# A causal mask moved partly into operand rows, and steps of an attention kernel's split moved in the order of three engines

## The chip, the cores and the metric

The kernel runs on one core of a Trainium2 chip. The metric is the device time of one execution in microseconds. A profiled execution is a further run, with its own time.

## The reference

The input is `x`, 16 sequences of 256 tokens with 128 features, in float32. Layer 0 is causal attention with 16 heads of width 8, then a residual and a layer norm. Layer 1 is a second block: layer norm, attention with the same heads but no mask, a residual, layer norm, a gate that sends each token to one of 8 experts (the argmax of the logits), the expert's two-layer MLP of width 512, a residual and a layer norm.

```python
scores = jnp.einsum('bhqd,bhkd->bhqk', q, k) / jnp.sqrt(jnp.float32(HD))
causal = jnp.triu(jnp.ones((s, s), dtype=bool), k=1)
scores = jnp.where(causal, -jnp.inf, scores)
attn = jax.nn.softmax(scores, axis=-1)
...
idx = jnp.argmax(logits, axis=-1)
mid = jax.nn.relu(jnp.einsum('th,ehf->etf', hn2, w1) + b1[:, None, :])
y = jnp.einsum('etf,efh->eth', mid, w2) + b2[:, None, :]
moe = y[idx, jnp.arange(hn2.shape[0])]
```

## The kernel before

**Jobs and slots.** A job is one sequence in one layer: jobs 0 to 15 are layer 0, jobs 16 to 31 layer 1. All engines run through slots n = -4 to 33. Slot n holds the exponentials of job n, and beside them the earlier steps of jobs n+1 to n+4 and the later ones of n-1 to n-3. A slot has two halves (`hf` 0 and 1) of units u = 0 to 7; a half job is eight heads. In a half, job n's exponential units for heads `hf` go with the maximum units of the other eight heads: job n+1 in the first half, job n+2 in the second. Layer 0 has 6 units per half job, layer 1 has 8. The order on each engine is written out by hand: `step` says at which unit of which half each function stands, and each engine takes its instructions strictly in that order. Each waits on semaphores for the others.

**Split.** q and k are split into three bfloat16 parts, so that bfloat16 products give the float32 scores. TensorE turns x (`turn_x`) and makes q and k (`score_qk`) in the bank `ps_x`. ScalarE makes the first part (`first_qk`), VectorE the remainder (`rest_qk`, tile `rest`), ScalarE the second part (`second_qk`), GpSimd the third (`third_qk`, the line `parts<-rest,parts`). SyncE writes the parts to DRAM (`store_parts`) and reads them back as operands (`load_ops`) into `qk_ops`, one of four buffers: 64 rows for each half job, 48 of them pairs of parts, rows 61 to 63 the parts of the row maximum (`load_max`). The rows between are 0 in q and 1 in k.

**Maximum and exponential.** A maximum unit multiplies rows 0 to 60 of q and k into a bank of `ps_max` (two banks, by turns), and in layer 0 adds the mask by products of `shifted_b` and `causal_g`, whose 64 rows are one half of the block's queries. VectorE reduces the bank to `negmax` (`reduce_unit`). Unit u can start only when unit u-2 is reduced. A unit of layer 0 with u < 4 has 2 heads x 256 keys, units 4 and 5 have 4 heads x 128 keys (the square block). GpSimd splits the maximum (`split_max`), TensorE turns it (`turn_max`), ScalarE copies it (`copy_max`), SyncE loads it as three more rows. The exponential units multiply all 64 rows into `ps_exp`, transposed, and ScalarE takes the exponential into `probs`; GpSimd zeroes what is masked (`mask_unit`, only layer 0). The maximum and the exponential products of a unit use different halves of TensorE's rows and run beside each other. `probs_v` multiplies with v in float32 into `ps_acc`; `copy_acc`, `turn_o`, `invert_denominators`, `scale_o`, `turn_oo`, `copy_ooT`, `project` and `add_residual` finish the attention; `y_statistics` to `normalise_y` (two instructions into `yn`) the layer norm.

**Gate.** In layer 1 `turn_hn`, `gate` and `route` give `onehot_b`. `rank` counts with products of triangular ones how many tokens go to each expert ahead of a token. `place` has three steps on VectorE: `at` is count plus base; `at` times `onehot_b`, and the base is moved on; the sum over experts is the row to which `scatter_rows` sends the token. After the slots come 39 tiles of 128 tokens for the experts.

## Time and profile before

| | us |
|---|---|
| median of 3 runs | 633.47 (630.85 to 633.98) |
| the profiled execution | 634.07 |
| its span in the trace | 632.0 |
| granted clock of TensorE over it, as a share of 2.4 GHz | 0.963 |
| slots until the last residual sum of the attention | 0 to 517 |
| experts to the end | 527 to 632 |

The 1.5 us between the time and the span lie outside the profiled instructions. An engine's busy time counts an instruction from its start to its end, latency included, so that TensorE's products, which overlap, fill more time than their columns take. "Idle before, releaser" is the time for which an engine stood still before an instruction, and what ended it; "issue" is idle time that ended with nothing that the profile shows.

### The profile page before, as it was taken

To read this page: it belongs to the slowest core of one execution; us is meant where nothing else is said; L and a number is where in the kernel's file an instruction comes from. 1 tells how busy PE (TensorE), PEld (TensorE's weight loads), DVE (VectorE), ACT (ScalarE), POOL (GpSimd) and SP (SyncE) were. 2 spreads that over 40 slices of the span, in tenths; PEclk is the share of its full clock that TensorE was granted. 3 is DMA by queue.
4 is the path that set the end of the run, shared out by engine and by line. 5 is a ranking of instruction groups with operands and counts; after the bars stand their busy time and mean duration, and the time that the engine had idled before them with its cause. 6 is when DMAs were issued, how large, how long until landed. Compare 5 with 4: busy or idle time off the path is not lost.

```text
span 632.0 us, 18823 instructions
## 1 busy us (share of the span) xinstructions
PE 558.7 (88%) x6051; PEld 334.4 (53%) x6052; DVE 481.1 (76%) x1368; ACT 422.8 (67%) x974; POOL 401.7 (64%) x878
## 2 busy tenths in 40 slices
PE   6999999999999998978999998899988961999992
PEld 3455555555555554434444444444444431999992
DVE  5577787777787788678899999999998444577772
ACT  2156666766666666567888788888877740888881
POOL 4245777777777887634566666666665553478783
PEclk9999999999999999789999999999999985899996
DMA  4878896656444565245455555555551104333320
GB/s 120 130 158 171 178 206 131 121 109 138 107 103 105 126 115 125 72 77 104 96 113 113 117 118 120 115 115 114 109 109 45 54 17 135 94 93 95 85 62 13
DMA packets 76642, 68.42 MB, mean 108 GB/s; under 512 B 10980, under 2 KB 67719, under 8 KB 76560
## 3 DMA queue, kind: packets, MB, share of 16 engines
q1 hardware_dynamic: 67632, 55.73, 42.4%
q10 hardware_dynamic: 6144, 5.27, 3.2%
q0 software_dynamic: 2784, 6.37, 3.0%
q8 instruction: 47, 0.77, 0.6%
q14 instruction: 35, 0.29, 0.2%
HBM read 44.26 MB, written 22.74 MB: 106 GB/s over the span
## 4 chain that ended last, share of the span: by engine, by line
PE 59%; DVE 19%; issue 9%; DMA 6%; ACT 3%; SPq 1%; POOL 0%; DVEq 0%; ACTq 0%; POOLq 0%
PE ps_max L500 12%; DVE negmax L984 10%; PE ps_acc L569 9%; PE ps_max L507 5%; PE ps_max L776 4%; PE ps_x L619 4%; PE ps_acc L788 3%; PE ps_acc L643 3%; PE ps_mv L590 3%; DMA parts_dram<-parts 3%; DMA qk_ops<-parts_dram 2%; PE ps_exp L538 2%; PE ps_exp L681 2%; PE ps_acc L629 2%; PE ps_exp L776 2%
## 5 line engine op out<-in xcount | busy, mean ns | idle before, releaser
L984 DVE TENSOR_REDUCE negmax<-ps_max 128x2 f32<-128x512 f32 (+1 forms) x448 | 299.5, 681 | 85.0 <-PE ps_max L507 56.0
L814 ACT ACTIVATE probs<-ps_exp 128x512 f32<-128x512 f32 x448 | 256.6, 595 | 91.6 <-PE ps_exp L538 85.3
L500 PE MATMUL ps_max<-qk_ops 61*128 61x256 bf16 (+1 forms) x1024 | 166.4, 261 | 32.1 <-DVE negmax L984 20.4
L538 PE MATMUL ps_exp<-qk_ops 64*128 64x256 bf16 (+1 forms) x1024 | 162.1, 262 | 0.9 <-ACT probs L814 0.6
L569 PE MATMUL ps_acc<-probs,v_aug 128*32 128x256 f32 (+1 forms) x2048 | 126.0, 363 | 1.1 <-POOL probs L1317 0.9
L500 PEld LDWEIGHTS ps_max<-qk_ops 61*128 61x128 bf16 x1024 | 60.7, 94 | 114.8 <-DVE negmax L984 50.7
L1317 POOL TENSOR_SCALAR_AFFINE_SELECT probs<-probs 128x256 f32<-128x256 f32 (+1 forms) x192 | 90.0, 483 | 37.3 <-ACT probs L814 36.2
L569 PEld LDWEIGHTS ps_acc<-probs,v_aug 128*32 128x32 f32 x2048 | 53.5, 110 | 53.6 <-issue 21.5
L507 PE MATMUL ps_max<-causal_g,shifted_b 64*128 64x256 bf16 (+2 forms) x384 | 72.9, 269 | 0.0
L538 PEld LDWEIGHTS ps_exp<-qk_ops 64*128 64x128 bf16 x1024 | 61.3, 94 | 5.5 <-ACT probs L814 4.0
L1330 POOL CAST m_parts<-negmax 128x16 bf16<-128x16 f32 x64 | 12.5, 195 | 65.0 <-DVE negmax L984 65.0
L1512 POOL DMA_INDIRECT out_dram<-zout,tokens x39 | 39.6, 1014 | 18.8 <-issue 11.3
L1409 POOL DMA_INDIRECT rows_dram<-rows,slot_u x32 | 33.2, 1038 | 24.7 <-DVE slot_u L1139 19.8
L619 PE MATMUL ps_x<-xT,w_in 128*128 128x256 f32 x128 | 42.8, 421 | 1.1 <-DMA w_in<-in_L_attn_Wk_dram 0.6
L1342 POOL TENSOR_TENSOR parts<-rest,parts 128x512 bf16<-128x512 f32 x32 | 37.0, 1156 | 6.6 <-ACT parts L862 6.6
L507 PEld LDWEIGHTS ps_max<-causal_g,shifted_b 64*128 64x128 bf16 x384 | 33.9, 95 | 2.9
L870 ACT ACTIVATE oT<-ps_acc 128x256 f32<-128x256 f32 x64 | 24.6, 385 | 16.0 <-PE ps_acc L569 16.0
L862 ACT ACTIVATE parts<-rest 128x512 bf16<-128x512 f32 x32 | 20.1, 627 | 21.2 <-DVE rest L993 17.7
L776 PE MATMUL ps_max<-tT,wt 128*128 128x128 f32 x208 | 30.5, 292 | 1.5 <-issue 0.9
L1349 POOL TENSOR_TENSOR xb<-xres,bo_all 128x256 f32<-128x256 f32 x32 | 23.2, 724 | 12.6 <-DVE y L1050 7.2
L936 ACT ACTIVATE midT<-ps_max,wt 128x128 f32<-128x128 f32 x104 | 29.6, 367 | 2.4 <-PE ps_max L776 1.8
L1248 DVE COPY wt<-w_all 128x644 f32 x39 | 19.7, 504 | 14.3 <-issue 9.1
(142 smaller groups left out, 942.2 us busy)
## 6 DMA issues: line engine op xcount, KB each, us to landing
parts_dram<-parts SPq DMA_DIRECT2D x32, 384.0 KB, 4.1
qk_ops<-parts_dram SPq DMA_DIRECT2D x64, 192.0 KB
qk_ops<-parts_dram SPq DMA_DIRECT2D x64, 128.0 KB
trow<-rows_dram SPq DMA_DIRECT2D x39, 130.0 KB, 2.1
qk_ops<-parts_dram SPq DMA_DIRECT2D x64, 64.0 KB
x_dram<-yn SPq DMA_DIRECT2D x16, 131.0 KB, 5.9
xin<-x_dram SPq DMA_DIRECT2D x16, 131.0 KB, 2.3
xin<-in_L_attn_x_dram SPq DMA_DIRECT2D x16, 128.0 KB, 2.7
```

What stands on the lines that cost most here:

```text
L500: last = nc.tensor.matmul(bank[:, a * nk:(a + 1) * nk], q_ops[at:at + MAX_ROWS, r, h, blk * P:(blk + 1) * P], k_ops[at:at + MAX_ROWS, r, h ...
L507: last = nc.tensor.matmul(cols, shifted_b[at:at + ROWS_G, (1 - lo) * ROWS_G:(1 - lo) * ROWS_G + P], mask, start=False, stop=(a == n_parts ...
L538: last = nc.tensor.matmul(bank[:, w * nq:(w + 1) * nq], k_ops[at:end, r, h, kb * P:(kb + 1) * P], q_ops[at:end, r, h, q0:S], start=(w == 0 ...
L569: last = nc.tensor.matmul(ps_acc[hf][32 * w:32 * w + 32, q0:S], v_aug[:, p, kb, h, :], rhs, start=(g == 0), stop=(g == 3), skip_group_chec ...
L619: last = nc.tensor.matmul(ps_x[:, t * S:(t + 1) * S], w_in[:, layer_of(k), t], xT[:, k % AHEAD], start=True, stop=True, skip_group_check=True)
L776: last = nc.tensor.matmul(bank[:, c * P:(c + 1) * P], wt[:, t % 3, c * P:(c + 1) * P], tT[:, t % 3], start=True, stop=True, skip_group_che ...
L814: nc.scalar.activation(probs[:, hf, u], ps_exp[u % 2][:], ACT.Exp, scale=SCALE).then_inc(exp_done, 1)
L984: nc.vector.tensor_reduce(dst, src, AX.X, ALU.max, negate=True).then_inc(max_reduced, 1)
L1317: nc.gpsimd.affine_select(out=v, in_=v, compare_op=ALU.is_ge, fill=zero_fill, base=0, pattern=pattern, channel_multiplier=-1).then_inc(mas ...
L1342: nc.gpsimd.tensor_tensor(parts[:, p, 2:4], rest[:], parts[:, p, 1:5:3], ALU.subtract).then_inc(qk_split, 1)
L1409: nc.gpsimd.indirect_dma_start(out=rows_dram, out_offset=bass.IndirectOffsetOnAxis(ap=slot_u[:, p, blk:blk + 1], axis=0), in_=rows[:, p, b ...
L1512: nc.gpsimd.indirect_dma_start(out=out_rows, out_offset=bass.IndirectOffsetOnAxis(ap=tokens[:, t % 6], axis=0), in_=zout[:, r], in_offset= ...
```

## The change

The mask of layer 0. Within each 128 x 128 block on the diagonal, the 64 x 64 square of the first 64 queries and the last 64 keys is masked in full. Two operand rows (48 and 49 of each half) now hold it: -3e38 for the queries, 1 for the keys, with one row for each diagonal block. GpSimd makes them in `block_mask`, SyncE loads them into the four buffers in the first slots and clears the rows in q when layer 1 takes the buffers over. The first mask product of a unit then has 64 columns per head instead of 128, as the second has.

The split. `rest_qk` and `normalise_y` move on VectorE from unit 5 of the second half to units 0 and 1 of the next slot's first half, `second_qk` on ScalarE from unit 6 of the second half to unit 1 of the next first half, `third_qk` on GpSimd from unit 1 to unit 2.

The placement. `rank` uses bank `ps_acc[0]` in place of `ps_x`, with the waits that go with it. The product of `at` and `onehot_b` moves from VectorE to GpSimd (`mask_places`), the last step of `place` from unit 3 to unit 4, `scatter_rows` from unit 3 to unit 5.

```diff
+MASK_AT = 6 * HD
...
+def at_slot(n):
+    return n // 2, n % 2, n
...
+        block_mask = sb("block_mask", [2, 3, S], BF16)
...
-        MASK_STEPS = 9
+        MASK_STEPS = 16
...
+            def load_block_masks(r):
+                for hf in range(2):
+                    at = hf * ROWS_G + MASK_AT
+                    for t in range(2):
+                        sp.dma_start(qk_ops[at:at + 2, r, t], block_mask[:, t].unsqueeze(1).to_broadcast([2, HH, S])).then_inc(mask_in[r], 16)
+            def clear_block_masks(r):
+                for hf in range(2):
+                    at = hf * ROWS_G + MASK_AT
+                    sp.dma_start(q_ops[at:at + 2, r], block_mask[:, 2].unsqueeze(1).to_broadcast([2, HH, S])).then_inc(mask_in[r], 16)
...
+            hold(sp, consts_ready, MASK_STEPS)
+            hold(sp, zeros_ready, 2)
+            load_block_masks(0)
...
                     load_ops(i, par, n, 2, 1)
+                    if 1 <= n + 2 < AHEAD:
+                        load_block_masks(n + 2)
+                    if B <= n + 2 < B + AHEAD:
+                        clear_block_masks((n + 2) % AHEAD)
...
+                    if k < AHEAD:
+                        pe.wait_ge(mask_in[k], 16 * 4)
+                    if B <= k < B + AHEAD:
+                        pe.wait_ge(mask_in[k % AHEAD], 16 * 6)
...
-                    cols = bank[:].rearrange("p (a s) -> p a s", a=nh)[:, :, nk - P + lo * ROWS_G:nk]
-                    mask = causal_g[at:at + ROWS_G, 0:P - lo * ROWS_G].unsqueeze(1).to_broadcast([ROWS_G, nh, P - lo * ROWS_G])
+                    to = nk - P + lo * ROWS_G
+                    cols = bank[:].rearrange("p (a s) -> p a s", a=nh)[:, :, to:to + ROWS_G]
+                    mask = causal_g[at:at + ROWS_G, 0:ROWS_G].unsqueeze(1).to_broadcast([ROWS_G, nh, ROWS_G])
...
                         if hf == 0:
                             pe.wait_ge(o_ready, 2 * job - 1)
+                            if k - 3 >= B:
+                                pe.wait_ge(base_moved, job - 2 - B)
...
-                    pe.wait_ge(base_moved, 2 * i + par - 2 - B)
+                    pe.wait_ge(logits_read, 2 * i + par - 2 - B)
...
-                if is_job(n + 3):
-                    pe.wait_ge(qk_rested, 2 * i + par + 4)
-                nc.tensor.matmul(ps_x[:, 0:BLK * E], below_b[:], onehot_b[:].rearrange("p b e -> p (b e)"),
+                if is_job(n - 1):
+                    pe.wait_ge(o_ready, 2 * (2 * i + par) - 1)
+                nc.tensor.matmul(ps_acc[0][:, 0:BLK * E], below_b[:], onehot_b[:].rearrange("p b e -> p (b e)"),
...
+                        if hf == 0 and is_job(n + 3):
+                            second_qk(*at_slot(n - 1))
...
-                    if u == 6 and hf == 1 and is_job(n + 4):
-                        second_qk(i, par, n)
...
-                    dve.wait_ge(rank_step, RANK_STEPS * job + 1)
-                    nc.vector.tensor_tensor(at[:], at[:], onehot_b[:], ALU.mult).then_inc(rank_step, 1)
-                    nc.vector.tensor_tensor(base[:], base[:], ps_x[:, BLK * E:(BLK + 1) * E], ALU.add).then_inc(base_moved, 1)
+                    dve.wait_ge(rank_step, job + 1)
+                    nc.vector.tensor_tensor(base[:], base[:], ps_acc[0][:, BLK * E:(BLK + 1) * E], ALU.add).then_inc(base_moved, 1)
...
-                    if u in (1, 2, 3) and hf == 0 and is_job(n - 3) and layer_of(n - 3) == 1:
-                        place(i, par, n, u - 1)
+                    if u in (1, 2, 4) and hf == 0 and is_job(n - 3) and layer_of(n - 3) == 1:
+                        place(i, par, n, u // 2)
                     if is_job(n + 1 + hf) and u < UNITS[layer_of(n + 1 + hf)]:
                         reduce_unit(i, par, n, hf, u)
                     if hf == 0:
+                        if u == 0 and is_job(n + 3):
+                            rest_qk(*at_slot(n - 1))
+                        if u == 1 and is_job(n - 2) and layer_of(n - 2) == 0:
+                            normalise_y(*at_slot(n - 1))
...
-                        if u == 5 and is_job(n + 4):
-                            rest_qk(i, par, n)
-                        if u == 5 and is_job(n - 1) and layer_of(n - 1) == 0:
-                            normalise_y(i, par, n)
...
+            def mask_places(i, par, n):
+                hold(pool, rank_step, 2 * i + par - 2 - B)
+                nc.gpsimd.tensor_tensor(at[:], at[:], onehot_b[:], ALU.mult).then_inc(at_masked, 1)
...
+            made(nc.gpsimd.memset(block_mask[:, 0], MASKED))
+            made(nc.gpsimd.memset(block_mask[:, 1], 1.0))
+            made(nc.gpsimd.memset(block_mask[:, 2], 0.0))
+            for t, first_key in enumerate((P, P + ROWS_G)):
+                made(nc.gpsimd.affine_select(out=block_mask[:, t], in_=block_mask[:, t], compare_op=ALU.is_ge, fill=0.0,
+                                             base=-first_key, pattern=[[1, S]], channel_multiplier=P))
+                made(nc.gpsimd.affine_select(out=block_mask[:, t], in_=block_mask[:, t], compare_op=ALU.is_ge, fill=0.0,
+                                             base=first_key + ROWS_G - 1, pattern=[[-1, S]], channel_multiplier=-P))
...
-                    if u == 1 and hf == 0 and is_job(n + 3):
-                        third_qk(i, par, n)
+                    if u == 1 and hf == 0 and is_job(n - 3) and layer_of(n - 3) == 1:
+                        mask_places(i, par, n)
                     if is_job(n) and layer_of(n) == 0 and u < UNITS[0]:
                         mask_unit(i, par, n, hf, u)
+                    if u == 2 and hf == 0 and is_job(n + 3):
+                        third_qk(i, par, n)
...
-                    if u == 3 and hf == 0 and is_job(n - 3) and layer_of(n - 3) == 1:
+                    if u == 5 and hf == 0 and is_job(n - 3) and layer_of(n - 3) == 1:
                         scatter_rows(i, par, n)
```

## Rows read from the trace of the kernel before

**Rows 1.** The page's first part: busy us, share of the span, instructions

```profile
PE 558.7 (88%) x6051; PEld 334.4 (53%) x6052; DVE 481.1 (76%) x1368; ACT 422.8 (67%) x974; POOL 401.7 (64%) x878
```

**Rows 2.** Windows: length; busy PE, PEld, DVE, ACT, POOL; PEclk, DMA share, GB/s

```profile
145.20:159.27 14.07, 13.70 (x182) 8.18 (x177) 11.04 (x30) 9.48 (x21) 10.76 (x26) 1.00 0.56 117
342.77:358.21 15.44, 14.15 (x165) 7.13 (x161) 14.34 (x43) 12.40 (x28) 10.06 (x21) 1.00 0.52 114
243.90:262.96 19.06, 16.32 (x150) 8.24 (x146) 14.12 (x34) 10.06 (x23) 11.22 (x25) 0.73 0.39 86
262.96:281.00 18.04, 14.13 (x154) 6.76 (x152) 14.16 (x35) 11.22 (x24) 8.82 (x22) 0.91 0.43 90
252.00:256.00 4.00, 4.00 (x32) 2.10 (x33) 2.29 (x5) 2.36 (x6) 2.85 (x6) 0.50 0.45 76
```

**Rows 3.** Groups by line and form, TensorE: busy us, mean ns, idle before

```profile
L507 PE MATMUL ps_max<-causal_g,shifted_b 64*128 64x256 bf16 x192 | 51.7, 269 | 0.0
...
L507 PE MATMUL ps_max<-causal_g,shifted_b 64*128 64x512 bf16 x64 | 24.2, 378 | 0.0
```

**Rows 4.** Timeline of TensorE, layer 0, first and last of four: start, us

```profile
155.97 0.23 PE L500 MATMUL ps_max<-qk_ops 61*128 61x128 bf16 x1
...
156.14 0.22 PE L500 MATMUL ps_max<-qk_ops 61*128 61x128 bf16 x1
```

**Rows 5.** Timeline of all engines in the same slot of layer 0

```profile
150.80 0.68 DVE L993 TENSOR_TENSOR rest<-ps_x,parts 128x512 f32<-128x512 f32 x1
...
151.40 0.60 DVE L1076 TENSOR_SCALAR yn<-y,mv_y,yn 128x128 f32<-128x128 f32 x2
151.51 0.63 ACT L862 ACTIVATE parts<-rest 128x512 bf16<-128x512 f32 x1 [1.09 <-DVE rest L993]
...
151.90 1.28 DVE L984 TENSOR_REDUCE negmax<-ps_max 128x2 f32<-128x512 f32 x2
...
152.77 0.27 PE L500 MATMUL ps_max<-qk_ops 61*128 61x256 bf16 x1 [0.37 <-ACT probs L814]
...
153.38 0.60 ACT L814 ACTIVATE probs<-ps_exp 128x512 f32<-128x512 f32 x1
...
153.88 0.26 ACT L829 ACTIVATE m_rows<-ps_mv 48x128 bf16<-48x128 f32 x1
...
154.30 0.71 PE L590 MATMUL ps_mv<-w_in,xT 128*128 128x128 f32 x4
...
155.01 0.28 DVE L1034 TENSOR_TENSOR o<-ps_acc,rden 128x128 f32<-128x128 f32 x1
```

**Rows 6.** Single lines of VectorE: ns min/median/max, first and last start

```profile
L1132 DVE TENSOR_TENSOR at<-at,onehot_b x16: 165/1038/1042, 319.8 to 525.0; 128x16 f32<-128x16 f32 x16
...
L1076 DVE TENSOR_SCALAR yn<-y,mv_y,yn x32: 335/342/720, 65.3 to 287.0; 128x128 f32<-128x128 f32 x32
```

**Rows 7.** Timeline of all engines in a slot of layer 1

```profile
347.40 0.86 DVE L997 SCALAR_TENSOR_TENSOR rest<-ps_x,bqk,parts 128x256 f32<-128x256 f32 x2
...
348.96 0.27 PE L500 MATMUL ps_max<-qk_ops 61*128 61x256 bf16 x1 [0.85 <-DVE negmax L984]
...
350.55 1.16 POOL L1342 TENSOR_TENSOR parts<-rest,parts 128x512 bf16<-128x512 f32 x1
350.70 1.04 DVE L1132 TENSOR_TENSOR at<-at,onehot_b 128x16 f32<-128x16 f32 x1
...
352.47 0.28 PE L500 MATMUL ps_max<-qk_ops 61*128 61x256 bf16 x1 [0.32 <-DVE negmax L984]
```

**Rows 8.** Timeline of TensorE: slot 0, and between the layers

```profile
39.53 0.27 PE L500 MATMUL ps_max<-qk_ops 61*128 61x256 bf16 x1 [1.28 <-DVE negmax L984]
...
250.83 0.37 PE L500 MATMUL ps_max<-qk_ops 61*128 61x256 bf16 x1 [1.97 <-issue]
```

**Rows 9.** Timeline: GpSimd's first split; SyncE's operand loads in a slot

```profile
8.64 1.15 POOL L1342 TENSOR_TENSOR parts<-rest,parts 128x512 bf16<-128x512 f32 x1 [4.33 <-ACT parts L862]
...
120.57 2.21 SPq L391 DMA_DIRECT2D qk_ops<-parts_dram  x6
```

24 lines of the change are left out of this document (13 added, 11 removed).

## The prediction

> **What bounds the kernel now.** I read four things in this order. The page's first part says which engines are near full: TensorE 88%, VectorE 76%, the others below 70% [rows 1]. That is a mean over stages with different limits, so I cut the span into stages with the windows [rows 2]. A slot of layer 0 takes 14.07 us and TensorE is busy for 13.70 of them, VectorE for 11.04. A slot of layer 1 takes 15.44 us, and there VectorE has 14.34 us, TensorE 14.15. Between the layers stand two slots of 19.06 and 18.04 us, with a granted clock of 0.73 and 0.91 and four microseconds at 0.50, TensorE's lower level of 1.2 GHz [rows 2]. Third, the timeline of one slot of each layer, for what is late there [rows 4, 5, 7]. Fourth, single lines whose durations vary [rows 6].
>
> Layer 0 is a chain of TensorE's products with one hole: 0.37 us before the product at 152.77. The chain behind it is the split. VectorE does `rest_qk` at 150.80 and the two `yn` at 151.40, ScalarE sat idle 1.09 us until `rest`, did `second_qk` at 151.51, and only then the exponentials [rows 5]. Layer 1 is bound by both engines in turn: TensorE waits for VectorE 0.85 us at 348.96 and 0.32 us at 352.47 [rows 7].
>
> **The change part by part.** *Mask products.* Per half job the four wide units lose 128 of 256 columns in their first mask product, the two square units 256 of 512; the counts of the forms (192 = 128 + 64, and 64) fit this [rows 3]. The mask products come last in a unit, behind the pair of maximum and exponential products that run beside each other, so nothing covers them. Four products of 128 columns, each with its own weights, start between 155.97 and 156.14, 0.057 us apart [rows 4]; 128 columns at 2.4 GHz are 0.053 us, so the weight loads add next to nothing. So 4 x 0.053 + 2 x 0.107 = 0.43 us per half job, 0.85 us per slot, 13.7 us over 32 half jobs if TensorE is the bound throughout. Bounds: nothing, if another engine takes over, and 13.7.
>
> The Trainium skill, TensorE: Matmul & The Clock Gate, Back-to-back issue gap, gives some 81 ns for a product of 128 columns in a stream of weight loads and products, against 0.057 us in the row. By that page a wide unit would save about 26 ns, a half job 0.32 us, and all of them 10.2 us. This trace disagrees; the sum takes the row.
>
> *Operand rows.* They lie in rows 48 and 49, inside the 61 that each product reads already, so products grow by nothing. They cost four DMAs for each of four buffers and two to clear each. SyncE issues six such loads in 2.21 us, 0.37 each [rows 9]; four are 1.5 us, with the next user of the operands half a slot (7 us) away. GpSimd makes the rows with seven small operations ahead of its first split, in front of which it is idle for 4.33 us [rows 9]. I cost these at nothing; without that cover the first maximum would come 2 us later.
>
> *Moved split and normalisation, layer 0.* I walk one slot from unit 4 of the second half on. Up to unit 2 of the next first half TensorE saves 0.11 + 0.11 + 0.05 + 0.05 us and the hole of 0.37 with 0.1 us of drain ahead of it that counts as busy: it starts at 151.98 instead of 152.77. A reduction takes 0.69 us and the next can start after 0.60 (two in 1.28 [rows 5]). `rest_qk` (0.68 [rows 5]) now stands behind reduction 0, which ends near 151.67; it ends near 152.26. ScalarE goes from `copy_acc` to `second_qk` (0.63) at 152.49, then the exponential of unit 2 (0.60) from 153.02, then `copy_max` (0.26), done at 153.77 where it was done at 154.14 [rows 5]. `score_v` waits for it: 153.85 against 154.30, a gain of 0.45; TensorE alone would be there at 153.43, so 0.42 is given back. On VectorE the same stretch now holds rest, reduction 1, the two `yn`, reduction 2, the reciprocal, reduction 3 and then `scale_o`, done at 155.14 against 155.29 [rows 5]; TensorE's turn of `o` follows it, and the gain is 0.37. From there TensorE sets the pace again: 0.11 for unit 5 and 4 x 0.053 for the second half. Together 0.69 us a slot, 13.4 us instead of 14.07. There are 13 such slots: **9.0 us**. Bounds per slot: 0 (the new waits eat all) and 0.85 + 0.37 = 1.22, so 0 to 15.9 us.
>
> *Beginning.* Six half jobs run before the first full period: 6 x 0.43 = 2.6 us; and of the 1.28 us before 39.53 [rows 8], where the first exponential stood behind the same `second_qk`, I take 0.5. **3.1 us**, bounds 0 and 3.9.
>
> *The two slots between the layers.* Here eight maximum units per half meet VectorE's old queue: `rest_qk`, `yn` and three reductions in one row, while TensorE waits 1.97 us at 250.83 [rows 8]; the clock falls to its lower level right after. Now these steps lie between reductions, each wait is under 1 us, and I expect no fall. Then VectorE bounds them: it is busy 14.12 and 14.16 us, 0.38 of each being the wait told below, and with 1.2 us of idle, as in layer 1, that makes 15.0 us each: 37.1 - 30.0 = **7.1 us**. Bounds 0 (fall and wait stay) and 37.1 - 2 x 13.75 = 9.6.
>
> *Layer 1: the mask of `at` goes to GpSimd.* `at<-at,onehot_b` takes 0.165 us at its shortest and 1.04 at the median [rows 6], because GpSimd's `third_qk` starts 0.15 us before it and holds it for its whole 1.16 us [rows 7]. The Trainium skill, SBUF — State Buffer, SBUF: two separate sides, says that GpSimd and a VectorE operation with two SBUF inputs exclude each other for a whole instruction; the trace agrees. All of the 0.96 us that it takes of VectorE's order goes away in ten slots. But `rest_qk` comes into the same stretch. Before, it began at 347.40 and most of its 0.79 us lay in time in which VectorE had nothing to reduce: TensorE's hole before 348.96 begins at 348.11, with units 6 and 7 through, so unit 6 was ready near 347.90 [rows 7] and only 0.2 us were in its way. Now: reductions 6 and 7 from 347.90, reduction 0 until 349.80, rest until 350.58, reduction 1 until 351.28; unit 3 starts at 351.37, later than its 351.24 before, the turns of the maximum and of `o` follow (0.85), and with ScalarE's `second_qk` ahead of the exponential of unit 2 (done 352.20) unit 4 starts at 352.28 against 352.47 [rows 7]. A gain of 0.19 a slot, 1.9 us in ten. Three slots of layer 1 have no placement yet; there TensorE would have come to unit 4 at 352.08, and they lose 0.2 each: together **1.3 us**. Bounds: -5.9 (all of the 0.59 on the path ten times) and 9.6 (0.96 ten times).
>
> *New waits.* `rank` now waits for `scale_o` of the half before, which is a unit earlier; `place` sees its bank filled before VectorE gets there. GpSimd's `mask_places` and `third_qk` are queued ahead of the scatter, which has until the next split. At the end one more hop between VectorE and GpSimd lies bare: -0.3 us.
>
> **Sum.** 3.1 + 9.0 + 7.1 + 1.3 - 0.3 = 20.2 us. The profiled execution took 634.07 us: 613.9. The median of the runs is 633.47, 0.1% below it. I say **614 us**.
>
> **The rivals.**
> *The fall of the clock stays.* If the handover still leaves TensorE idle for 2 us, the term of 7.1 is nearly gone: 621 us. For it: VectorE's sum is unchanged there. Against: the wait sits exactly behind the steps that move. 0.17.
> *Layer 0 gives all back.* The normalisation `yn` moves in between reductions 1 and 2, where GpSimd masks probabilities. Its median is 0.342 us but 0.720 at worst [rows 6]. Twice 0.38 more on a queue on which `scale_o` already sets the pace takes 0.69 down to near 0: 634 - 3 - 7 - 1 = 623. The same exclusion rule of the Trainium skill (SBUF — State Buffer, SBUF: two separate sides) counts for a VectorE operation in a two-port mode. I give it 0.12, since in the slot shown two `yn` took 0.60 with GpSimd at work [rows 5].
> *Everything is recovered.* VectorE's 0.96 us comes back in layer 1 in full and layer 0 reaches 1.0 us a slot: 614 - 8.3 - 4.0 = 602. For it: the new waits of my walk are each under 0.5 us and hang on sums of ten durations. Against: `rest_qk` loses the cover that it had. 0.12.
> *Slower.* ScalarE works in order. `second_qk` now stands in front of exponential 2, and if `rest` comes late no exponential and no `copy_max` passes it. In layer 0 this decides at 0.69 us later than my 152.26, in layer 1 at 0.19. At 1.5 us late in both layers it is 23 x 1.5 = 34 us more: 648. For it: ScalarE idles 1.09 us for the same step now [rows 5]. Against: only one reduction and nothing from TensorE stands ahead of `rest` there. 0.05.
> *No effect at all:* a hidden mask product and a hidden lock: 634. The rows speak against both. 0.01.
>
> **How the numbers follow.** My forecast has 0.53, with its own range 609 to 619. The range of 607 to 625 takes in the clock rival and the layer 0 rival, and leaves out most of the recovered and the slower case, some 0.15. Within 0.5% (3 us) is about what a measurement of this kernel can't tell from no change. Faster 0.93, same 0.02, slower 0.05.
>
> **What would show it.** The forms of L507 turn into 256 products of 64x128 and 128 of 64x256. A layer 0 slot of 13.4 us, with TensorE's waits before `score_v` and the turn of `o`, not before unit 2. The two slots between the layers at 15 us and a clock of 1.0. A layer 1 slot of 15.2 us with `at<-at,onehot_b` gone from VectorE. I am wrong if `yn` takes 0.7 us in layer 0, if ScalarE sits idle in front of `second_qk`, or if the lower clock is still in the windows between 245 and 280.

## The result and the profile after

The changed kernel takes **629.07 us** in the median of 20 runs (624.13 to 633.36), the kernel before 632.56 us in 20 runs beside it. The ratio is 0.994, with a 95% interval of 0.991 to 0.997: faster by 0.6%, where 614 us was forecast. Here and below, a median counts every run of a kernel, and a ratio leaves out the slow ones, those more than 1.5% above its fastest, so that the two can differ. The profiled execution took 628.32 us with a span of 626.2, 5.8 us below the span before. Its first part of the page stands against [rows 1]:

```profile
PE 551.6 (88%) x6051; PEld 335.0 (54%) x6052; DVE 469.6 (75%) x1352; ACT 420.1 (67%) x974; POOL 407.0 (65%) x901
```

I cut both spans at the residual sums `y<-ps_acc,xb` (one a job), so that each term of the forecast has a measured counterpart. The forecast of 9.0 us is for 13 slots of layer 0, and that of 7.1 us for the two slots between the layers, which are the middle two of the four periods:

| stretch | before | after | gain | forecast |
|---|---|---|---|---|
| start to the first residual sum | 59.1 | 68.7 | **-9.6** | +3.1 |
| layer 0, 12 periods | 170.7 | 161.0 | +9.7 | +9.0 |
| four periods between the layers | 66.9 | 63.7 | **+3.2** | +7.1 |
| layer 1, 11 periods | 169.6 | 167.3 | +2.3 | +1.3 |
| rest, with the expert stage | 165.7 | 165.5 | +0.2 | -0.3 |

The two slots between the layers alone take 33.2 us instead of 37.1, a gain of 3.9. Of the 9.7 us of layer 0 the first three periods give 1.0 and the nine behind them 8.7.

Windows of the kernel after, columns as in [rows 2]: a slot of layer 0, one of layer 1, the two between the layers, then the beginning.

```profile
150.80:163.91 13.11, 12.86 (x182) 8.09 (x178) 10.80 (x29) 9.35 (x21) 10.64 (x26) 1.00 0.63 123
339.00:354.21 15.21, 14.28 (x168) 7.05 (x164) 13.54 (x42) 12.37 (x27) 10.31 (x22) 1.00 0.53 117
...
244.10:258.80 14.70, 12.57 (x154) 6.58 (x150) 13.43 (x35) 9.60 (x22) 11.19 (x26) 1.00 0.56 114
258.80:277.30 18.50, 14.29 (x154) 7.10 (x150) 14.41 (x35) 10.89 (x25) 8.83 (x21) 0.91 0.42 89
...
31.60:37.00 5.40, 3.44 (x15) 1.73 (x16) 1.38 (x2) 0.35 (x1) 0.41 (x2) 0.50 0.51 136
37.00:43.00 6.00, 6.00 (x26) 3.04 (x25) 2.08 (x3) 0.62 (x3) 0.00 (x0) 0.50 0.42 89
43.00:52.00 9.00, 8.71 (x70) 5.08 (x68) 5.68 (x12) 4.53 (x9) 4.96 (x12) 0.50 0.63 124
```

In a slot of layer 0 TensorE's busy time fell from 13.70 us [rows 2] to 12.86, by 0.84 of the 0.85 us of the mask products. From 31.6 to 52 us it runs at 1.2 GHz, which the kernel before never does ahead of 250 us. The mask products are in the expected forms (against [rows 3]):

```profile
L540 PE MATMUL ps_max<-causal_g,shifted_b 64*128 64x128 bf16 x256 | 36.4, 223 | 0.0
L540 PE MATMUL ps_max<-causal_g,shifted_b 64*128 64x256 bf16 x128 | 25.4, 279 | 0.0
```

The moved split in the same slot of layer 0, against [rows 5]: ScalarE's idle 1.09 us ahead of its second part is gone, and the wait before `score_v` is there, but it is 0.25 us.

```profile
157.11 0.68 DVE L1028 TENSOR_TENSOR rest<-ps_x,parts 128x512 f32<-128x512 f32 x1
...
157.93 0.62 ACT L897 ACTIVATE parts<-rest 128x512 bf16<-128x512 f32 x1
...
158.31 0.60 DVE L1111 TENSOR_SCALAR yn<-y,mv_y,yn 128x128 f32<-128x128 f32 x2
...
159.24 0.71 PE L625 MATMUL ps_mv<-w_in,xT 128*128 128x128 f32 x4 [0.25 <-ACT m_rows L864]
```

Where the beginning goes, the timeline of SyncE and TensorE shows. This is the load of job 1:

```profile
24.51 0.71 SPq L411 DMA_DIRECT2D qk_ops<-parts_dram  x2
25.26 2.66 SPq L383 DMA_DIRECT2D qk_ops<-block_mask  x4
```

```profile
29.76 0.27 PE L540 MATMUL ps_max<-causal_g,shifted_b 64*128 64x256 bf16 x1
...
33.55 0.58 PE L532 MATMUL ps_max<-qk_ops 61*128 61x256 bf16 x2 [3.21 <-issue]
```

The row loads cost SyncE 0.67 us each, against 0.37 for an operand load [rows 9], and the last of job 1's lands at 33.5 us, 5.6 us after the fourth was issued. The first product of job 1 waits for all four, TensorE for 3.21 us. The same again ahead of job 3: 2.35 us until 67.56.

### The profile page after: what moved, and what is told of

It is laid out like the page before. It is cut to its first block, busy times and chain, and to the rows that moved or that the text cites. A ratio compares the mean times of both kernels' runs of the same rounds, so it can differ in the third digit from the quotient of the medians.

```text
span 626.2 us, 18874 instructions
## 1 busy us (share of the span) xinstructions
PE 551.6 (88%) x6051; PEld 335.0 (54%) x6052; DVE 469.6 (75%) x1352; ACT 420.1 (67%) x974; POOL 407.0 (65%) x901
## 4 chain that ended last, share of the span: by engine, by line
PE 71%; DVE 10%; issue 8%; ACT 5%; DMA 2%; POOL 2%; SPq 1%; ACTq 0%; DVEq 0%; POOLq 0%
PE ps_max L532 16%; PE ps_acc L604 15%; DVE negmax L1019 5%; PE ps_x L654 5%; PE ps_max L811 4%; PE ps_max L540 4%; PE ps_acc L678 3%; PE ps_mv L625 3%; PE ps_acc L823 3%; PE ps_exp L571 3%; PE ps_acc L664 3%; DVE rest L1032 2%; ACT probs L849 2%; PE ps_acc L671 2%; PE ps_mv L823 2%
## 5 line engine op out<-in xcount | busy, mean ns | idle before, releaser
L532 PE MATMUL ps_max<-qk_ops 61*128 61x256 bf16 (+1 forms) x1024 | 168.8, 264 | 28.8 <-DVE negmax L1019 15.6
L571 PE MATMUL ps_exp<-qk_ops 64*128 64x256 bf16 (+1 forms) x1024 | 164.1, 263 | 0.9 <-ACT probs L849 0.6
L532 PEld LDWEIGHTS ps_max<-qk_ops 61*128 61x128 bf16 x1024 | 60.5, 95 | 114.1 <-issue 61.2
L1351 POOL TENSOR_SCALAR_AFFINE_SELECT probs<-probs 128x256 f32<-128x256 f32 (+1 forms) x192 | 89.9, 482 | 31.6 <-ACT probs L849 30.4
L604 PEld LDWEIGHTS ps_acc<-probs,v_aug 128*32 128x32 f32 x2048 | 53.6, 110 | 48.4 <-issue 14.6
L540 PE MATMUL ps_max<-causal_g,shifted_b 64*128 64x128 bf16 (+1 forms) x384 | 61.8, 242 | 0.0
L1376 POOL TENSOR_TENSOR parts<-rest,parts 128x512 bf16<-128x512 f32 x32 | 37.0, 1157 | 15.6 <-ACT parts L897 14.4
L654 PE MATMUL ps_x<-xT,w_in 128*128 128x256 f32 x128 | 44.1, 432 | 1.0 <-ACT xT L874 1.0
L540 PEld LDWEIGHTS ps_max<-causal_g,shifted_b 64*128 64x128 bf16 x384 | 35.4, 99 | 3.8
L905 ACT ACTIVATE oT<-ps_acc 128x256 f32<-128x256 f32 x64 | 24.5, 383 | 16.5 <-PE ps_acc L604 16.4
L664 PE MATMUL ps_acc<-ident,oT 128*128 128x128 f32 x128 | 28.3, 303 | 0.7 <-ACT oT L905 0.7
```

Source lines behind the costliest of these rows:

```text
L532: last = nc.tensor.matmul(bank[:, a * nk:(a + 1) * nk], q_ops[at:at + MAX_ROWS, r, h, blk * P:(blk + 1) * P], k_ops[at:at + MAX_ROWS, r, h ...
L540: last = nc.tensor.matmul(cols, shifted_b[at:at + ROWS_G, (1 - lo) * ROWS_G:(1 - lo) * ROWS_G + P], mask, start=False, stop=(a == n_parts ...
L571: last = nc.tensor.matmul(bank[:, w * nq:(w + 1) * nq], k_ops[at:end, r, h, kb * P:(kb + 1) * P], q_ops[at:end, r, h, q0:S], start=(w == 0 ...
L604: last = nc.tensor.matmul(ps_acc[hf][32 * w:32 * w + 32, q0:S], v_aug[:, p, kb, h, :], rhs, start=(g == 0), stop=(g == 3), skip_group_chec ...
L654: last = nc.tensor.matmul(ps_x[:, t * S:(t + 1) * S], w_in[:, layer_of(k), t], xT[:, k % AHEAD], start=True, stop=True, skip_group_check=True)
L664: last = nc.tensor.transpose(ps_acc[hf][:, blk * P:(blk + 1) * P], oT[:, hf, blk * P:(blk + 1) * P], ident[:])
```

## The experiments

Sixteen kernels, each run beside the kernel before. First sum and fourth sum are the times of the first and the fourth residual sum in the profiled execution; "between" is the four periods between the layers. These columns come from one execution each: the changed kernel and "normalise first" are the same up to slot 16, and their fourth sums are at 111.5 and 114.0 us.

| kernel | median us | ratio (95%) | first sum | fourth sum | layer 0 slot | between | layer 1 slot |
|---|---|---|---|---|---|---|---|
| before | 632.56 | | 59.1 | 102.9 | 14.07 | 66.9 | 15.44 |
| after | 629.07 | 0.994 (0.991-0.997) | 68.7 | 111.5 | 13.11 | 63.7 | 15.21 |
| rows early | 628.41 | 0.988 (0.977-1.000) | 62.5 | 109.4 | 13.11 | 62.9 | 15.21 |
| moves alone | 621.74 | 0.981 (0.974-0.989) | 58.0 | 101.4 | 13.83 | 59.8 | 15.21 |
| split back | 625.38 | 0.988 (0.980-0.996) | 60.0 | 103.3 | 13.38 | 63.9 | 15.18 |
| rows alone | 624.72 | 0.985 (0.975-0.995) | 59.4 | 101.6 | 13.38 | 62.9 | 15.44 |
| wide too | 632.76 | 0.992 (0.988-0.997) | 68.2 | 112.4 | 13.83 | 62.7 | 15.21 |
| kept busy | 626.0 | 0.988 (0.985-0.991) | 70.5 | 114.9 | 13.12 | 64.0 | 15.21 |
| rows 4 to 13 | 623.98 | 0.988 (0.981-0.996) | 58.2 | 107.0 | 13.11 | 62.3 | 15.21 |
| rows 4 to 15 | 625.4 | 0.984 (0.975-0.994) | 58.6 | 110.1 | 13.12 | 60.5 | 15.21 |
| rows 8 to 15 | 618.22 | 0.976 (0.971-0.981) | 58.7 | 101.7 | 13.12 | 62.9 | 15.21 |
| moves, weights later | 619.29 | 0.978 (0.974-0.982) | 57.8 | 99.3 | 13.84 | 59.8 | 15.21 |
| rows 4 to 15, weights later | 617.5 | 0.977 (0.972-0.981) | 57.8 | 97.9 | 13.11 | 60.5 | 15.21 |
| rows 8 to 15, weights later | 619.87 | 0.980 (0.976-0.985) | 57.8 | 99.3 | 13.11 | 62.1 | 15.21 |
| normalise first | 625.72 | 0.990 (0.987-0.994) | 67.2 | 114.0 | 13.11 | 59.9 | 15.21 |
| rows in front | 625.82 | 0.988 (0.985-0.992) | 59.3 | 111.8 | 13.12 | 61.3 | 15.21 |
| all mended | **612.71** | 0.972 (0.968-0.977) | 58.1 | 98.3 | 13.11 | 59.6 | 15.21 |
| mended, weights in 4 to 11 | 615.66 | 0.975 (0.971-0.979) | 58.2 | 98.4 | 13.12 | 61.1 | 15.21 |

### Parts of the change

**Rows early.**

```diff
-                    if 1 <= n + 2 < AHEAD:
-                        load_block_masks(n + 2)
+                if n == -2:
+                    for r in range(1, AHEAD):
+                        load_block_masks(r)
```

> The changed kernel with one difference: the mask rows of buffers 1 to 3 are loaded by ScalarE's DMA queue two slots ahead of the first job instead of by SyncE behind the six operand loads of the same job. Theory A, the rows arrive late: TensorE's wait of 3.21 us that ends at 33.55 and of 2.35 us that ends at 67.56 are gone, the stretches at the lower clock behind them too, the first residual sum comes at 58 us or earlier instead of 68.7, the steady layer 0 slot stays 13.11 us, the whole takes 616 to 619 us. Rival B, the rows are not what is late (the operand loads themselves, or the split, which now stands later in the slot, hold the first products up): the first residual sum stays near 68 us and the whole near 629 us.

The waits of 3.21 and 2.35 us are gone, but the first sum comes at 62.5, not 58, and the whole shows no gain over the change that the runs could tell (the intervals overlap). ScalarE issues the twelve loads from 12.42 to 21.00 us, and its `second_qk` of job 1 stands behind them, at 21.05 instead of 12.73 in the changed kernel. The parts are stored later, the operand loads of job 1 are issued at 25.95 instead of 23.05, TensorE waits 0.92 us for them at 31.39, and the clock is at its lower level from 34 to 47 us. Theory A was right on the two waits; this edit put another in their place.

**Moves alone.** No row loads, clears or waits for them, and the old products:

```diff
-                    mask = causal_g[at:at + ROWS_G, 0:ROWS_G]...
+                    mask = causal_g[at:at + ROWS_G, 0:P - lo * ROWS_G]...
```

> The changed kernel without the operand rows: mask products of 128 columns twice as in the kernel before, no loads or clears of mask rows, everything else moved as in the change. Theory A (late rows make the slow beginning, and the moves are worth little in layer 0): first residual sum at 58 to 59 us, layer 0 slot near 13.9 us (13.11 plus the 0.85 us of mask products), the two slots between the layers as in the changed kernel less the waits of 1.11 and 0.72 us, layer 1 slot 15.2 us, in all 622 to 626 us. My prediction's own split of the terms gives a layer 0 slot of 13.65 us and 620 us. Rival B (the moved split makes the slow beginning): first residual sum near 68 us, in all about 638 us, slower than before.

First sum 58.0: the moved split doesn't harm the beginning. (One small part of the change, left here as in the changed kernel, is not described above: in slot -3 VectorE clears v and two of the q buffers between the two halves of the slot instead of ahead of them.) The change without its mask rows is 1.9% faster than before, better than the whole change. The four periods between the layers are 59.8 us, 7.1 less than before, but in the two slots that the forecast of 7.1 was for it is 6.6: they take 14.50 and 16.01 us, not 15.0 each.

**Split back.** Rows early, the mask of `at` still on GpSimd, the four steps of the split and the normalisation at their old places (two of them shown):

```diff
-                        if u == 0 and is_job(n + 3):
-                            rest_qk(*at_slot(n - 1))
...
+                        if u == 5 and is_job(n + 4):
+                            rest_qk(i, par, n)
```

> The first kernel of this call (rows loaded early) with rest_qk, normalise_y, second_qk and third_qk back at their old places; the mask of at stays on GpSimd, and the ranks in their new bank. Theory A: the moves cost and give little in layer 0, so its slot takes 13.2 to 13.4 us; the two slots between the layers take 18 to 19 us each, as before; in layer 1 the whole 0.96 us of the lock comes back without the price of the moved rest, so its slot takes 14.6 to 14.9 us; in all 613 to 617 us. Rival (the lock was not on the path, the moved split is what gained): layer 1 slot 15.3 to 15.5 us, in all 621 us or more.

Layer 1 takes 15.18 us, not 14.6 to 14.9: without the moved split the lock, with the new bank and placement that go with it, is worth 0.26 us a slot. The two slots between the layers take 16.5 and 17.8 us, not 18 to 19, and the whole 625.4, not 613 to 617.

**Rows alone.** The kernel before, with the early rows as above and the narrow products:

```diff
+                    mask = causal_g[at:at + ROWS_G, 0:ROWS_G]...
-                    mask = causal_g[at:at + ROWS_G, 0:P - lo * ROWS_G]...
```

> The kernel before with the operand rows and the narrow mask products alone, the rows loaded early by ScalarE's queue. If a mask product's columns lie wholly on TensorE's path: layer 0 slot 13.22 us (14.07 less 0.85), first residual sum at 56.5 us, between the layers as before, layer 1 slot 15.44 us, in all 618 to 620 us. If other engines take over: a layer 0 slot of 13.6 us or more and 624 us or more.

13.38 us instead of 13.22: alone the narrow products give 0.69 us of their 0.85, the moves alone 0.24, both 0.96. The first sum is at 59.4 us, not 56.5, and the whole takes 624.7, not 618 to 620.

Between the layers, where nothing was expected, it takes 62.9 us instead of 66.9, though no step of the split has moved. The wait behind which the clock fell in the kernel before, 1.97 us at 250.83 [rows 8], stands here too:

```profile
243.35 0.27 PE L531 MATMUL ps_max<-qk_ops 61*128 61x256 bf16 x1 [2.07 <-issue]
```

The clock stays at 2.4 GHz behind it and is at its lower level once, for 3.4 us from 258.95, where the kernel before spends 10.2 us there from 250.39 and 3.4 more from 270.87. So in these profiles more than half of the 7.1 us comes without the moves to which the prediction gave all of it. Why the clock holds here was not tried.

### The beginning

**Wide too.** Rows early, and the wide products beside them:

```diff
-MASKED = -3.0e38
+MASKED = -1.5e38
-                    mask = causal_g[at:at + ROWS_G, 0:ROWS_G]...
+                    mask = causal_g[at:at + ROWS_G, 0:P - lo * ROWS_G]...
```

> The kernel with early operand rows (first of the first call), with the wide mask products of the kernel before put back beside the rows, so that the loads and clears are the same and TensorE has the old 0.85 us more to do in a slot of layer 0 (the mask's value is halved, as both now add to one square). Theory C, narrower products leave TensorE less work beside VectorE's order between the layers, it idles longer and its clock falls: here the four periods between 226 and 290 take 59.5 to 60.5 us as in the kernel with the moves alone, against 62.9 with narrow products, the layer 0 slot takes 13.83 us, and the clock stays at 2.4 GHz after 31 us as well. Theory D, the DMAs of the rows are what costs between the layers and at the beginning: those periods stay at 62 to 63 us, with the lower clock in them.

The layer 0 slot is 13.83 as said. The four periods stay at 62.7 us and the clock falls in both places, so theory C is out: less work on TensorE is not what lets it fall. Theory D has its number, but not its reason, as the runs on slot 16 below show. With the same row loads and narrow products the first sum was at 62.5 us, here it is at 68.2; the lower clock lasts 20.5 us (from 32.4) instead of 13.7, and the wide products add their part.

**Kept busy.** The changed kernel with extra products during the waits.

```diff
+                if u == 0 and of == 0 and k in (1, 3):
+                    pe.wait_ge(max_reduced, done - 1)
+                    for _ in range({1: 28, 3: 20}[k]):
+                        nc.tensor.matmul(ps_max[0][:, 0:S], q_ops[0:MAX_ROWS, k - 1, 0, 0:P], ...)
```

> The changed kernel with TensorE kept at work while it waits for the mask rows: 28 additional products of 256 columns ahead of the first maximum product of job 1 and 20 ahead of that of job 3, whose results are overwritten. The rows land as late as before. If the clock's fall is the larger part of the 9.6 us lost at the beginning: the clock stays at 2.4 GHz from 30 to 56 us and the first residual sum comes at 61 to 64 us instead of 68.7. If the wait itself is the larger part: first residual sum at 67 us or later, the clock notwithstanding.

```profile
31.60:47.60 16.00, 12.61 (x124) 7.82 (x122) 9.13 (x17) 5.33 (x11) 5.88 (x18) 1.00 0.64 117
```

```profile
49.39 0.37 PE L538 MATMUL ps_max<-qk_ops 61*128 61x256 bf16 x1 [3.73 <-issue]
```

The clock stays at 2.4 GHz from 31.6 to 47.6 us, where it had fallen, but not to 56 as expected: it is at its lower level from 47.6 to 54.5. The first sum is no earlier, 70.5. TensorE comes sooner to job 2 and waits 3.73 us there, for row loads that land at 49.3. So in this profile one wait has gone over into the next: split, store, load and maximum follow each other in a ring, and the row loads are a part of it. But the profiled execution took 632.49 us, and the median of the eight runs is 626.0, 3 us below the change. By this the clock counts for some 3 us in the whole; how much of the 9.6 us at the beginning is the wait and how much the clock, this run doesn't settle.

**Rows in front.**

```diff
                 if is_job(n + 2):
+                    if 1 <= n + 2 < AHEAD:
+                        ...
+                        load_block_masks(n + 2)
                     load_ops(i, par, n, 2, 0)
                     load_ops(i, par, n, 2, 1)
-                    if 1 <= n + 2 < AHEAD:
-                        load_block_masks(n + 2)
```

> The changed kernel with the four row loads of jobs 1 to 3 issued by SyncE ahead of the six operand loads of the same job instead of behind them. Theory G, their place in the queue is what costs (they land behind 36 groups of operand packets and the first product waits for all): TensorE's waits of 3.21 us at 33.55 and 2.35 us at 67.56 fall to 1.5 us or less, the first residual sum comes at 63 to 65 us instead of 68.7, the whole takes 623 to 626 us. Theory H, any four more loads in this stretch cost, as split, store, load and maximum follow each other in a ring there and the issue alone is 2.7 us: the operand loads land 2 to 3 us later instead, and the first residual sum stays at 67 us or more.

SyncE's loads for job 2, here and in the changed kernel:

```profile
34.60 2.73 SPq L383 DMA_DIRECT2D qk_ops<-block_mask  x4
37.44 2.25 SPq L411 DMA_DIRECT2D qk_ops<-parts_dram  x6
```

```profile
39.82 2.25 SPq L411 DMA_DIRECT2D qk_ops<-parts_dram  x6
42.12 2.72 SPq L383 DMA_DIRECT2D qk_ops<-block_mask  x4
```

First sum 59.3: theory G, and more than it asked for. Their place in SyncE's order makes the 9.4 us between these two profiles. The edit does two things at once: the rows, which need not wait for the parts of the split, are issued earlier, and they have no operands of their job ahead of them in the queue. The Trainium skill, DMA: Bandwidth & Descriptors, Queues, rings and completion order, says that each DMA engine takes a queue's descriptors in ring order; here the rows of job 2 land at 49.5 us, 4.7 us after the last was issued, when they stand behind the operands, and at 38.6, 1.3 us after it, when they stand in front of them, before the last operands at 46.5. But by the fourth sum the lead is gone, 111.8 against 111.5, and the median is 3 us below the change, not 9.

### Where the lead goes: 60 to 110 us

**Rows 4 to 13** and **rows 4 to 15.** The loads start with job R0 = 4, the clears with job C0 = 14 or 16, each a slot ahead of the operand loads; products are narrow from R0 to C0 and wide elsewhere.

```diff
+                if R0 <= n + 3 < R0 + AHEAD:
+                    buffer_free(i, par, n)
+                    load_block_masks((n + 3) % AHEAD)
+                if C0 <= n + 3 < C0 + AHEAD:
+                    buffer_free(i, par, n)
+                    clear_block_masks((n + 3) % AHEAD)
```

> The changed kernel with operand rows and narrow products in jobs 4 to 13 alone; jobs 0 to 3 and the last two of layer 0 keep the wide products. The rows are loaded and cleared by SyncE a slot ahead of the operand loads of their job, as the buffer is free there. If the rows cost only where the beginning and the handover stand, this has both gains: first residual sum at 58 us, ten periods of layer 0 at 13.11, the four between the layers 59.8 us in all, layer 1 slot 15.21; 0.72 x 10 = 7 us below the kernel with the moves alone, near 614 us. If the loads in the steady slots delay others there, the periods between 60 and 120 us are over 14 us and the whole is 620 us or more.

> As the kernel before in this call, with narrow products up to job 15 and the clears for jobs 16 to 19, still a slot early. It differs from that one by the narrow products of jobs 14 and 15 alone. Theory C (narrow products thin out TensorE's work beside VectorE): the clock falls near the slot of job 15 and the four periods between the layers take 62 to 63 us, 2 to 3 us slower than the other. Theory D (it was the clears' late landing): no waits for them, no fall, about 59 us for the four, 1 us faster than the other.

First sums 58.2 and 58.6, as with the moves alone, then first and third periods of 15.7 and 20.0 us, and of 17.7 and 20.6. Between the layers the kernel with more narrow products is the faster one, 60.5 us against 62.3, which speaks against theory C once more. The waits of the second kernel from 90 to 103 us (us in total, times, longest):

```profile
POOL xb L1392 <- DMA xres<-in_L_attn_x_dram: 4.5, 1, 4.5
PEld ps_acc L613 <- POOL probs L1360: 4.3, 3, 2.2
PE ps_acc L613 <- POOL probs L1360: 3.3, 2, 1.7
```

GpSimd's `add_bias` waits 4.5 us for the load of `xres`, the causal mask of the probabilities is queued behind it, and TensorE waits for that; the clock is at its lower level from 98.6 us on for 10 us. ScalarE loads 4 MB of expert weights in the same slots, so the load may be late because the queues are full. That is theory E, and the next runs test it.

**Rows 8 to 15** (R0 = 8, C0 = 16), **the weights later**, and **both.**

```diff
-                    if u == 4 and 0 <= n < E // 2:
-                        load_expert(2 * n + hf)
+                    if u == 4 and hf == 1 and 4 <= n < 4 + E:
+                        load_expert(n - 4)
```

> The changed kernel with operand rows and narrow products in jobs 8 to 15 alone, loaded by SyncE in the slots of jobs 5 to 8 (120 to 175 us), in which the weights of the expert stage are no longer on the queues. Theory E, the loads of the rows cost wherever the DMA queues are full (up to about 110 us) and nothing elsewhere: first residual sum at 58 us, the periods up to 110 us as in the kernel with the moves alone (13.8, 13.8, 15.7), eight periods at 13.1, no period over 14 us between 120 and 230, in all 5 us below the kernel with the moves alone, 615 to 618 us. Rival: the row loads delay TensorE by 5 us and more in those slots too; then 621 us or more.

> The kernel with the moves alone (no operand rows), and the sixteen loads of expert weights by ScalarE's queue, two loads a slot in slots 4 to 11 instead of four a slot in slots 0 to 3. Theory E: the period of 15.7 us near 90 us, in which TensorE waits 1.4 us for operand loads, shrinks to 13.9 to 14.3 us; in all 619 to 620 us. Rival (the loads of the other constants, or nothing of the kind): it stays over 15 us and the whole at 621.7.

> Operand rows in jobs 4 to 15, as in the kernel of the second call, and the expert weights two loads a slot in slots 4 to 11. There the periods behind the first residual sum were 17.7 and 20.6 us. Theory E (row loads among the weight loads): both shrink, to 14 to 15 us, and the clock doesn't fall in 60 to 110 us; in all 612 to 616 us. Rival (SyncE's own order or the row loads' number is what delays): they stay at 16 us or more, and the whole over 620.

> Operand rows in jobs 8 to 15 and the expert weights two loads a slot in slots 4 to 11, so both are on the queues at the same time between 110 and 175 us. Theory E by its size: the queues have room there (a DMA share of 0.55 to 0.6 in the steady slots without the weights), so the periods stay at 13.8 and 13.1 us, and this is the fastest, 613 to 616 us. Rival: the weight loads now disturb the steady slots, with periods over 15 us between 110 and 180, and it is no faster than with the rows alone.

Theory E holds for the place: out of the crowded stretch the same row loads cost nothing (no period between 120 and 230 us is over 13.9, and the whole takes 618.2), and without the weights the periods of 17.7 and 20.6 us become 13.78 and 13.28. Windows of the two kernels with rows 4 to 15, from the first to the fourth sum, with the weights early and later:

```profile
58.60:110.10 51.50, 45.60 (x530) 26.68 (x526) 33.68 (x86) 28.34 (x61) 32.24 (x78) 0.87 0.77 165
```

```profile
57.80:97.90 40.10, 39.40 (x530) 24.30 (x524) 32.47 (x85) 28.01 (x61) 31.81 (x76) 1.00 0.63 134
```

It misses in size: the weights in slots 4 to 11 disturb other slots (the 15.7 us period of the moves alone becomes 13.87, but there is one of 15.2 later; 14.0, 14.75 and 14.9 with rows 4 to 15), and rows 8 to 15 with the weights there take 619.9 us, not 613 to 616. Rows 4 to 15 with the weights later take 617.5, not 612 to 616.

### Slot 16

**Normalise first.**

```diff
-                        if u == 1 and is_job(n - 2) and layer_of(n - 2) == 0:
+                        if u == (0 if n == B else 1) and is_job(n - 2) and layer_of(n - 2) == 0:
                             normalise_y(*at_slot(n - 1))
```

> The changed kernel with one step moved in one slot: in slot 16, the second between the layers, normalise_y runs directly behind rest_qk instead of behind the next reduction. In the changed kernel the second yn of that slot takes 1.25 us instead of 0.34 (from 267.36), beside GpSimd's third part of the split, and TensorE waits 1.46 us at 269.27, ahead of 3.5 us at the lower clock. Theory F, this meeting is what the handover term lost: yn takes 0.34 us, the wait shrinks to 0.5 us, no lower clock between 262 and 280, the slot of 18.48 us takes 16.0 to 16.9, and the whole 1.5 to 2.5 us less than the changed kernel, 626.5 to 627.5. Rival: the clock falls there all the same, as VectorE bounds the slot; it keeps over 18 us.

The timeline of the changed kernel in slot 16 (start, us; the two `yn` are one row):

```profile
267.11 1.50 DVE L1111 TENSOR_SCALAR yn<-y,mv_y,yn 128x128 f32<-128x128 f32 x2
...
267.37 1.15 POOL L1376 TENSOR_TENSOR parts<-rest,parts 128x512 bf16<-128x512 f32 x1 [1.16 <-ACT parts L897]
...
268.53 0.68 DVE L1019 TENSOR_REDUCE negmax<-ps_max 128x2 f32<-128x512 f32 x1
...
269.27 0.28 PE L532 MATMUL ps_max<-qk_ops 61*128 61x256 bf16 x1 [1.46 <-DVE negmax L1019]
```

and with the one step moved:

```profile
268.02 0.60 DVE L1111 TENSOR_SCALAR yn<-y,mv_y,yn 128x128 f32<-128x128 f32 x2
...
268.85 1.15 POOL L1376 TENSOR_TENSOR parts<-rest,parts 128x512 bf16<-128x512 f32 x1 [1.27 <-ACT parts L897]
...
269.28 0.28 PE L532 MATMUL ps_max<-qk_ops 61*128 61x256 bf16 x1 [0.65 <-DVE negmax L1019]
```

The slot takes 16.18 us instead of 18.48, without the lower clock: theory F. The four periods take 59.9; the slot is 2.3 us of these 3.8, and 1.2 more stand in the first of the four, in which this kernel shows no wait for the clears. The whole, 625.7, is below the expected 626.5, but its interval overlaps that of the change. Of the kernels with operand rows and the moves, all ten with the old order, the change among them, show this `yn` at 1.21 or 1.25 us, and none of the three with the new one; the two without rows show 0.34. The clock falls behind it in seven of the ten.

**All mended.** Rows 4 to 15, the new order in slot 16, and one expert's weights a slot in slots 16 to 23 (in its twin in slots 4 to 11):

```diff
-                    if u == 4 and 0 <= n < E // 2:
-                        load_expert(2 * n + hf)
+                    if u == 4 and hf == 1 and B <= n < B + E:
+                        load_expert(n - B)
```

> All that the runs so far speak for: operand rows in jobs 4 to 15 with their loads and clears a slot early, normalise_y behind rest_qk in slot 16, and the expert weights one expert a slot in slots 16 to 23, in layer 1. If nothing new collides: first residual sum at 57.8 us, layer 0 periods at 13.1 us from the second on with none over 14.5, the four periods between the layers 59 to 60 us, layer 1 at 15.21; in all 611 to 613 us. If the weights disturb layer 1, periods over 15.5 us stand between 290 and 410 and the whole is at 615 us or more.

> As the kernel ahead of it in this call, with the expert weights in slots 4 to 11 as in the third call. There four periods of layer 0 were 14 to 14.9 us. Expected 1.3 us below the kernel of the third call by theory F if its slot 16 shrinks from 16.92 to 16.0 us (it had the slow yn but no fall of the clock), about 616 us in the median, and 3 to 4 us behind the kernel with the weights in layer 1.

612.7 us, 2.8% faster than before and, by the two ratios (0.972 to 0.994), 2.2% faster than the change. The windows of layer 0, of the four periods between the layers and of layer 1 all have the clock at 2.4 GHz:

```profile
98.30:216.60 118.30, 115.95 (x1574) 72.81 (x1566) 97.42 (x254) 84.57 (x182) 97.35 (x230) 1.00 0.61 125
216.60:276.20 59.60, 52.20 (x631) 27.26 (x623) 51.48 (x130) 42.01 (x91) 37.85 (x90) 1.00 0.57 119
276.20:443.50 167.30, 157.91 (x1760) 77.49 (x1756) 148.47 (x433) 136.57 (x287) 110.41 (x237) 1.00 0.62 136
```

With the weights in slots 4 to 11 the clock fell once more, at 257.6 us in slot 16, whose `yn` takes 0.34 us, so the meeting is not the only way to that fall; four periods of layer 0 took 13.6 to 14 us.

## Why the prediction was wrong

**Beginning: the step that failed.** "Four are 1.5 us, with the next user of the operands half a slot (7 us) away ... I cost these at nothing." Each of the three numbers was off. A row load takes SyncE 0.67 us, so four are 2.7. The user is not half a slot away while the pipeline fills: in the kernel before the operands of job 1's first half are in at 28.4 us, TensorE begins with them at 30.73, and those of the second half come at 32.3. And I counted from the issue, not from the landing, 5.6 us later behind the operands in the same queue. By the spans the forecast is off by 14.4 us, and 12.7 of them lie here: -9.6 instead of +3.1. For 9.4 us of these the kernel with the rows in front shows the cause, their place in SyncE's order. The rest is the forecast's own +3.1: the kernel without rows has its first sum 1.1 us earlier than before, and the earliest of all is 1.4 us earlier, at 57.8. The mask products' 2.6 us were taken as lying on the path while the pipeline fills, and no run shows it; what holds this stretch at 58 us stays open. What the lost 9.4 us would have been worth is another matter: moved in front, the rows let the kernel run into the full queues of 60 to 110 us. The lead lasted to the fourth sum where the row loads and the weights stood apart (101.7 with rows 8 to 15; 97.9 with rows 4 to 15 and the weights later). Rows in front with the weights moved was not run.

**Between the layers: 7.1 forecast, 3.9 measured in its two slots.** Two slots of 15.0 us at the full clock were forecast. The first came at 14.7, the second at 18.5 with 3.4 us at the lower clock. With the moves alone the two gave 6.6 us, and 6.2 with `normalise_y` a step earlier, so the size is near there, though the second slot is 16.0 and 16.2 us, not 15.0. What I had missed is a meeting of `yn` with GpSimd's third part of the split. My rival "layer 0 gives all back" had this very mechanism, but put it into layer 0, at 0.72 us; there the two `yn` take 0.60 in all. It strikes once, in slot 16, for 1.25 us, and TensorE's wait of 1.46 us and the lower clock follow. The rule of the Trainium skill that I had beside it (SBUF — State Buffer, SBUF: two separate sides), that the two exclude each other, fits: `yn` ends 0.08 us after GpSimd's instruction.

I had also put the clears at nothing. In the changed kernel those of job 16 land at 242.94 us, and TensorE waits for them:

```profile
243.03 0.27 PE L532 MATMUL ps_max<-qk_ops 61*128 61x256 bf16 x1 [1.11 <-issue]
```

This is the first of the four periods. It takes 14.35 us, and 13.2 in the kernels with narrow products up to job 15 whose clears go out a slot earlier.

And the moves are not the only way to this gain: the kernel with the rows alone has 4.0 us of it with the wait still in place.

**Layer 0: 0.96 us a slot, 0.69 forecast.** The product term came in full with the moves beside it, 0.84 us of busy time. The walk gave back too much: I had 0.53 us of idle time left in a slot, it is 0.25, as the wait before `score_v` is 0.25 us and none stands at the turn of `o`.

**Layer 1: 0.23 us a slot, 0.19 forecast, and right by two errors.** I had 0.96 us for the lock less 0.77 for the moved `rest_qk`. The split-back kernel, with `rest_qk` at its old place, has 15.18 us: the lock is worth 0.26 and the move costs 0.03. Both terms were too large, and that their difference came out is luck. VectorE's busy time fell by 0.80 us and its idle time rose by 0.57. What holds the slot at 15.2 us was not tried and stays open.

**The rivals.** Of the numbers that I gave, 634 (no effect) was nearest to 629, and not by its mechanism: the mask products were not hidden, and gains and losses cancelled. The clock's rival at 621 had one thing right, that the lower clock is still there between the layers (3.4 us from 270.55; the kernel before has 10.2 and 3.4 us of it), but the larger fall is at 31.6 us, where I had none. The slower case by ScalarE's order didn't occur: `second_qk` waits for nothing in either layer.

## What to carry to other kernels

A transfer is not hidden because its user is far away in the steady state: ask where it lands in the slots in which the pipeline fills, behind what in its queue, and what it makes late for others there. Ask of an added load also whether it can go earlier: the buffer of these rows is free a slot before its operands are loaded. And a sum of parts can hide one that loses: measured alone, the moves gave 1.9%, the whole 0.6%.

## What the runs showed of the hardware

- **Who waits in a meeting of VectorE and GpSimd isn't settled by the start that the profile shows.** `yn` started at 267.363 and GpSimd's operation at 267.374, and it was `yn` that took 1.25 us. With the moves alone `yn` started at 262.797, GpSimd 0.12 us later, and `yn` took 0.34 and GpSimd 1.23 instead of 1.15. Here a shift of 0.1 us between two queues, brought about by an edit elsewhere, went with 0.9 us more for `yn`, and in seven of ten kernels with the clock's fall behind it.
- **The spread of the runs goes with the clock.** Over the changed kernel's 20 runs the fastest, 624.13 us, had a mean granted clock of 0.967, and the slowest, 633.36, of 0.946. Single profiles of such a kernel can differ by more than the edits that one looks for.
- **The clock's fall wasn't tied to one length of wait here.** The kernel before waits 1.28 us at 39.53 [rows 8] and 2.4 GHz stays; with rows alone a wait of 1.33 us at 38.9 is followed by 3.4 us at 1.2 GHz. Before it stood 1.08 us more of waiting at 18.7, which the kernel before doesn't have. Between the layers it is the other way round: 1.97 us at 250.83 with the fall in the kernel before, 2.07 us at 243.35 without it in the rows alone.
